# Convolution on three engines: GpSimd makes three units of four products instead of four of three, and TensorE sums 22 units a batch in a new order

## The chip, the cores and the metric

The kernel runs on one core of a Trainium2 chip. The metric is the device time of one execution in microseconds (us). The engines are TensorE (PE in the profile), VectorE (DVE), ScalarE (ACT), GpSimd (POOL) and SyncE (SP).

## The reference

The kernel computes two transformer-like layers on an input of 8 x 512 x 128. The change touches only the first part of the first layer, a dynamic convolution over 31 taps whose weights are computed from the data:

```python
avg = jnp.cumsum(x, axis=1) / jnp.arange(1, l + 1, dtype=x.dtype)[None, :, None]
ci = avg.reshape(b, l, H, d).transpose(0, 2, 1, 3).reshape(b * H, l, d)
pc = ci @ W_pe + b_pe
dyn, gate = (pc[..., :K], pc[..., K:])
energy = stt + jax.nn.sigmoid(gate) * dyn
w = jax.nn.softmax(energy, axis=-1)
...
for kk in range(K):
    out = out + w[:, :, kk:kk + 1] * padded[:, kk:kk + l, :]
conv_loc = ...
v = conv_loc @ W_fc.T + residual
```

After it come a layer normalisation, a feed-forward block with 4-bit quantised weights, a test-time-training attention and a mixture of experts. They are the same before and after.

## The kernel before, in words

There are NB = 8 batches of L = 512 tokens and D = 128 channels. A tile is 128 x 512 float32. The stage with the convolution runs from about 37 to 295 us of the span, one batch after the other, with the weights of batch b + 1 computed while batch b is summed.

**Products and units.** A product is one tap times its weight, a tile of 128 x 512. VectorE makes NDVE = 19 of the 31 (line 1829), from the window in SBUF and the weight in PSUM, and each is a unit of its own. GpSimd makes NPOOL = 12 (line 936), both inputs in SBUF, and adds PT = 3 of them into a unit (line 943): four units a batch. TensorE adds all 23 units in a PSUM bank, each by a product with the identity, which is two matmul records of line 1405 for a unit. VectorE's units lie in 7 buffers, GpSimd's in 3.

**Order.** No scheduler is at work: each engine's order in a batch is a string. In that of TensorE (line 207) v is a unit of VectorE and p one of GpSimd; F1 turns the next batch's tokens (line 1321), F2 turns the averages back (1327), G0 to G3 are the matmuls for dyn and gate (1337, 1338), H0 to H3 turn the energies (1346), B1 and B2 finish the batch before (1356, 1362). VectorE's string is `t scan t t scale t t t pr0 t t t t pr1 res mx0 t pr2 t t t mx1 t pr3 t t mx2 t mx3 t quant sum`: t is a product, mx3 needs H3, "quant" is a slice of other work that is done beside the batches (the layer normalisation's factors in batch 0; the quantised weights of the later block in batches 1 to 5, lines 578 to 600, two of whose instructions, 595 and 597, fall in batch 4; none in batches 6 and 7), "sum" is the weights' sum and its reciprocal (1798, 1800), "scan" is the cumulative sum of the next batch (1773). After the scan GpSimd makes the average (line 886), on which F2 waits. ScalarE takes the exponentials (line 1095), the last of them after mx3.

**GpSimd.** For each batch it waits for the four exponentials, makes its first product, then the next batch's average, then the other products and the additions, and at the end adds beta to a tile of X (`x_beta`, line 915, both inputs in SBUF). Only then does it come to the next batch's first product. In the last batch there is no next batch to prepare.

Of the kernel before, what the change touches and what calls it, by code (L numbers as in the profile page):

```python
# [33 lines left out]
def build(nc, L0_attn_x, L0_attn_W_pe, L0_attn_b_pe, L0_attn_stt_energy, L0_attn_W_fc, L0_attn_gamma,  # L34
# [18 lines left out]
    with ExitStack() as ctx:  # L53
# [42 lines left out]
        def view(at, *shape, dt=None):  # L96
            n = int(np.prod(shape))
            v = arena[:, at:at + n]
            if dt is not None:
                v = v.bitcast(dt)  # L100
            if len(shape) == 1:
                return v
            names = "abcdef"[:len(shape)]
            return v.rearrange(f"p ({' '.join(names)}) -> p {' '.join(names)}",
                               **{n: s for n, s in zip(names[1:], shape[1:])})
# [33 lines left out]
        cvs = view(o + 2 * L, L)  # L139
        cvT = view(o + 3 * L, L)  # L140
        o += 4 * L
        NV, NU, PT = 7, 3, 3
        prodv = view(o, NV, L)
        o += NV * L
        prodp = view(o, NU, L)
# [58 lines left out]
        res_ready = signal("res_ready")  # L204


        PE_ORDER = "F1 v v v F2 G0 v B1 v G1 v B2 v H0 G2 v p v H1 G3 v v p H2 v v v H3 v p v v v p v".split()
        DVE_ORDER = "t scan t t scale t t t pr0 t t t t pr1 res mx0 t pr2 t t t mx1 t pr3 t t mx2 t mx3 t quant sum".split()
        ACT_ORDER = "w1 rows sig0 cvT en0 w2 sig1 en1 sig2 en2 sig3 en3 exp0 exp1 exp2 exp3 w0 xn".split()
        assert PE_ORDER.count("v") == DVE_ORDER.count("t") == NDVE and PE_ORDER.count("p") == NPU and PE_ORDER[-1] == "v"  # L210

# [1099 lines left out]
        def _(pe):  # L1311
# [65 lines left out]
            for b in range(NB):  # L1377
                more, first = b + 1 < NB, True
                for at_, what in enumerate(PE_ORDER):
                    kind, g = what[0], int(what[1]) if len(what) > 1 else 0  # L1380
# [12 lines left out]
                    elif kind in "vp":  # L1393
                        last = at_ == len(PE_ORDER) - 1
                        if kind == "v":
# [944 lines left out]
```

## Time and profile before

| | |
|---|---|
| median of 3 runs | 1450.8 us (1448.94 to 1450.99) |
| the profiled execution | 1447.38 us, span 1445.6 us |
| PE, DVE, POOL busy over the span | 80%, 65%, 35% |
| VectorE's products (L1829) | 152, mean 676 ns |
| GpSimd's products (L936) and additions (L943) | 96, mean 1194 ns; 64, mean 1271 ns |
| TensorE's records for units (L1405) | 368, busy 172.7 us |

The shares are means over the whole kernel, of which the convolution is less than a fifth; what bounds it is read from its own stretch. The columns of PEclk give the clock that TensorE was granted, as a share of 2.4 GHz: 1.00 is 2.4 GHz, 0.50 is 1.2 GHz, and a value between is a stretch with both.

### The profile page before, as it was taken

The page shows a single profiled execution, that of the slowest core. Times are in us where ns is not written, and L with a number is a line of the kernel's source. Part 1 is how long each engine was busy: PE and PEld are TensorE (multiplying, and loading weights), DVE is VectorE, ACT ScalarE, POOL GpSimd, SP SyncE. Part 2 cuts the span into 40 slices and gives each one's busy share as a digit, 9 for nine tenths or more (in the row PEclk, how much of TensorE's full clock was granted, in tenths as well). Part 3 has the DMA queues.
Part 4 walks back from the last instruction along what each step waited for, and adds up shares of the span by engine and source line. Part 5 has one row for each costly group of instructions (what it writes and reads, how often), then busy time and mean ns, then how long its engine had stood idle before and what let it go on. Part 6 is the DMA issues. An engine that isn't in the chain of part 4 may idle for free.

```text
span 1445.6 us, 16560 instructions
## 1 busy us (share of the span) xinstructions
PE 1162.2 (80%) x4825; PEld 691.3 (48%) x4825; DVE 943.4 (65%) x2037; ACT 447.0 (31%) x844; POOL 507.3 (35%) x461
## 2 busy tenths in 40 slices
PE   3899999914756744899999889999988997399990
PEld 2444444402435522455555645555565665277770
DVE  5788888775679798576677466776744665323324
ACT  3544544235333322121221322121233232233340
POOL 4778888932235247200000000000000466245551
PEclk9899999966978775899999999999999998599995
DMA  4311222000000004100019000000000112434415
GB/s 136 109 57 57 73 68 77 7 0 1 1 0 0 1 7 165 40 22 15 22 51 382 15 8 22 15 22 16 6 15 7 47 50 70 124 88 126 111 46 184
DMA packets 60188, 81.82 MB, mean 57 GB/s; under 512 B 8620, under 2 KB 34622, under 8 KB 59617
## 3 DMA queue, kind: packets, MB, share of 16 engines
q1 hardware_dynamic: 55201, 72.54, 16.0%
q0 software_dynamic: 4672, 8.55, 1.9%
q8 instruction: 27, 0.44, 0.1%
q14 instruction: 32, 0.26, 0.1%
q10 hardware_dynamic: 256, 0.03, 0.0%
HBM read 33.77 MB, written 31.99 MB: 45 GB/s over the span
## 4 chain that ended last, share of the span: by engine, by line
PE 64%; DVE 18%; issue 7%; POOL 4%; ACT 4%; DMA 2%; SPq 1%; DVEq 0%; POOLq 0%; ACTq 0%
PE banks L1516 45%; PE banks L1405 7%; PE banks L1551 2%; PE banks L1337 2%; PE banks L1338 2%; PE banks L1493 1%; DVE arena L1990 1%; DVE X L1878 1%; PE banks L1346 1%; DVE arena L682 1%; POOL arena L936 1%; DVE arena L1798 1%; DVE q_small L649 1%; ACT XN L1158 1%; POOL arena L943 1%
## 5 line engine op out<-in xcount | busy, mean ns | idle before, releaser
L1516 PE MATMUL banks<-arena 128*128 128x128 f32 (+4 forms) x1516 | 392.2, 397 | 7.6 <-DVE arena L2084 4.5
L1516 PEld LDWEIGHTS banks<-arena 128*128 128x128 f32 (+1 forms) x1516 | 209.4, 191 | 89.3 <-issue 61.5
L1405 PE MATMUL banks<-arena,ident 128*128 128x512 f32 x368 | 172.7, 601 | 10.8 <-DVE arena L1829 9.8
L1022 POOL IOTA arena<- 128x32 f32 x1 | 0.2, 204 | 508.5 <-DVE ttt_val_w L2091 508.5
L2029 DVE TENSOR_TENSOR arena<-banks,arena 128x512 f32<-128x512 f32 x64 | 44.3, 692 | 133.2 <-ACT arena L1228 133.2
L936 POOL TENSOR_TENSOR arena<-arena 128x512 f32<-128x512 f32 x96 | 112.2, 1194 | 14.8 <-ACT arena L1095 14.8
L1054 POOL DMA_INDIRECT expert_out_scratch<-arena x80 | 80.5, 1006 | 97.0 <-DVE arena L2286 76.0
L1405 PEld LDWEIGHTS banks<-arena,ident 128*128 128x128 f32 x368 | 67.1, 192 | 87.5 <-issue 64.4
L1829 DVE TENSOR_TENSOR arena<-arena,banks 128x512 f32<-128x512 f32 x152 | 96.2, 676 | 0.5 <-PE banks L1405 0.5
L1231 ACT ACTIVATE arena<-banks 128x512 f32<-128x512 f32 x64 | 38.2, 597 | 145.4 <-PE banks L1551 145.4
L943 POOL TENSOR_TENSOR arena<-arena 128x512 f32<-128x512 f32 x64 | 81.3, 1271 | 5.0
L1516 PEld LDWEIGHTS banks<-ttt_proj_w,arena 128*128 128x128 f32 x512 | 66.6, 191 | 32.0 <-ACT arena L1231 30.0
L1234 ACT ACTIVATE arena<-banks 128x128 f32<-128x128 f32 x64 | 17.8, 278 | 200.5 <-PE banks L1569 200.5
L1026 POOL DMA_INDIRECT expert_in_scratch<-arena,put_at x64 | 62.7, 979 | 34.5 <-issue 18.9
L1306 ACT ACTIVATE arena<-banks,b_s 128x410 f32<-128x410 f32 (+1 forms) x96 | 57.2, 603 | 51.7 <-PE banks L1516 44.9
L1516 PE MATMUL banks<-ttt_gate_w,arena 128*128 128x512 f32 x128 | 66.5, 601 | 8.2 <-DMA arena<-k_scratch 7.4
L1516 PE MATMUL banks<-ttt_proj_w,arena 128*128 128x128 f32 x512 | 67.7, 275 | 1.4 <-ACT arena L1231 1.4
L1516 PE MATMUL banks<-ttt_val_w,arena 128*128 128x512 f32 x128 | 66.4, 601 | 0.0
L1516 PE MATMUL banks<-ttt_proj_wT,arena 128*128 128x512 f32 x128 | 65.6, 594 | 0.7 <-ACT arena L1234 0.7
L2033 DVE TENSOR_TENSOR arena<-arena,banks 128x512 f32<-128x512 f32 x64 | 44.1, 689 | 6.6 <-DVE arena L2029 1.2
L1551 PEld LDWEIGHTS banks<-ident,arena 128*128 128x128 f32 x256 | 26.8, 141 | 44.6 <-DVE arena L2033 38.8
L1432 PE MATMUL banks<-ident,arena 128*128 128x128 f32 x32 | 5.6, 305 | 52.2 <-POOL arena L971 52.2
(316 smaller groups left out, 2145.3 us busy)
## 6 DMA issues: line engine op xcount, KB each, us to landing
arena<-arena SPq DMA_DIRECT2D x64, 224.0 KB
arena<-expert_in_scratch SPq DMA_DIRECT2D x16, 580.5 KB
expert_in_scratch<-arena SPq DMA_DIRECT2D x4, 1225.5 KB
expert_in_scratch<-arena SPq DMA_DIRECT2D x5, 967.5 KB
arena<-kT_scratch SPq DMA_DIRECT2D x16, 256.0 KB, 2.7
arena<-k_scratch SPq DMA_DIRECT2D x16, 256.0 KB, 2.7
arena<-in_L_ffn_W_dram SPq DMA_DIRECT2D x16, 256.0 KB, 3.1
arena<-expert_out_scratch SPq DMA_DIRECT2D x8, 512.0 KB, 7.1
```

What stands on the lines that cost most here:

```text
L936: pool.tensor_tensor(out=by_heads(dst), in0=window(b, k), in1=ws[:, b % 2, :, k:k + 1].to_broadcast([P, HT, HD]), op=ALU.mult).then_inc(po ...
L943: ins = pool.tensor_tensor(out=unit, in0=unit, in1=ptmp[:, i, :], op=ALU.add)
L1026: pool.indirect_dma_start(out=buf_dram, out_offset=bass.IndirectOffsetOnAxis(ap=put_at[:, a:a + 1], axis=0), in_=XR[:, a // TOPK, :], in_o ...
L1054: pool.indirect_dma_start(out=y_dram, out_offset=bass.IndirectOffsetOnAxis(ap=y_at[0:r, s, j:j + 1], axis=0), in_=yo[0:r, b, j % 4, :], in ...
L1231: nc.scalar.activation(hT[:, q, :], bank[2][:], ACT.Copy).then_inc(tt["hT"].sem, tt["hT"].unit)
L1306: nc.scalar.activation(hE[:, c, at:at + w], bank[2 + q][:, 0:w], ACT.Gelu_apprx_tanh, bias=b1_s[:, s, c:c + 1]).then_inc(ex["gelu"].sem, e ...
L1405: m = nc.tensor.matmul(bank[ACC[b % 2]][:], ident[:], src, start=first, stop=last)
L1516: return nc.tensor.matmul(out_, lhsT, rhs, start=start, stop=stop)
L1551: t = nc.tensor.transpose(bank[2][:, x * P:(x + 1) * P], t_h[:, q, x * P:(x + 1) * P], ident[:])
L1829: nc.vector.tensor_tensor(by_heads(prodv[:, n % NV, :]), window(b, k), bank[WB[q % 2]][:, (k - lo) * HT:(k - lo + 1) * HT].unsqueeze(2).to ...
L2029: TT(t_s[:, q, :], bank[0][:], t_sig[:, q, :], ALU.mult).then_inc(tt["s"].sem, tt["s"].unit)
L2033: TT(t_h[:, q, :], t_s[:, q, :], bank[1][:], ALU.mult).then_inc(tt["h"].sem, tt["h"].unit)
```

## The change

GpSimd's 12 products of a batch are grouped into three units of four instead of four units of three. The additions into units go from 8 to 9 a batch, TensorE's units from 23 to 22, and there is one more scratch tile for products. TensorE's string is written anew for three p.

```diff
@@ -139,7 +139,7 @@
-        NV, NU, PT = 7, 3, 3
+        NV, NU, PT = 7, 3, 4
@@ -204,7 +204,7 @@
-        PE_ORDER = "F1 v v v F2 G0 v B1 v G1 v B2 v H0 G2 v p v H1 G3 v v p H2 v v v H3 v p v v v p v".split()
+        PE_ORDER = "F1 v v v F2 G0 v B1 v G1 v B2 v H0 G2 v v p H1 G3 v v H2 v v v p H3 v v v v p v".split()
```

On TensorE, from G3 of a batch to the next batch's F1, the difference reads as follows; L1338 is the end of G3, the two L1346 are H2 and H3, L1321 is F1.

```order
 L1337 MATMUL banks<-arena,w_dyn 128x512
 L1338 MATMUL banks<-arena,w_gate 128x512
-L1405 MATMUL banks<-arena,ident 128x512 x3
-L1346 MATMUL banks<-ident,arena 128x128 x4
-L1405 MATMUL banks<-arena,ident 128x512 x3
-L1346 MATMUL banks<-ident,arena 128x128 x4
-L1405 MATMUL banks<-arena,ident 128x512 x7
+L1405 MATMUL banks<-arena,ident 128x512 x2
+L1346 MATMUL banks<-ident,arena 128x128 x4
+L1405 MATMUL banks<-arena,ident 128x512 x4
+L1346 MATMUL banks<-ident,arena 128x128 x4
+L1405 MATMUL banks<-arena,ident 128x512 x6
 L1321 MATMUL banks<-ident,XN 128x128 x4
```

H2 stands one unit earlier, H3 where it was (16 units of the batch ahead of it, both times), and behind H3 there are six units instead of seven.

On GpSimd, the end of a batch, its x_beta (L915) and the start of the next, before:

```order
L936 TENSOR_TENSOR arena<-arena 128x512 [waits summed_p]
L936 TENSOR_TENSOR arena<-arena 128x512
L936 TENSOR_TENSOR arena<-arena 128x512 [waits pprod]
L943 TENSOR_TENSOR arena<-arena 128x512 [waits pool_step] x2
L915 TENSOR_TENSOR X<-X,beta 128x512 [waits ln_out,consts_in]
L936 TENSOR_TENSOR arena<-arena 128x512 [waits summed_p,shifted_in1,e_exp]
L886 TENSOR_TENSOR arena<-arena,inv_count 128x512 [waits back_mm,gates,scanned]
```

and of the change (the first batch's end, where the unit's buffer was never used, so that summed_p isn't waited for):

```order
L936 TENSOR_TENSOR arena<-arena 128x512 x3
L936 TENSOR_TENSOR arena<-arena 128x512 [waits pprod]
L943 TENSOR_TENSOR arena<-arena 128x512 [waits pool_step] x3
L915 TENSOR_TENSOR X<-X,beta 128x512 [waits ln_out,consts_in]
L936 TENSOR_TENSOR arena<-arena 128x512 [waits summed_p,shifted_in1,e_exp]
L886 TENSOR_TENSOR arena<-arena,inv_count 128x512 [waits back_mm,gates,scanned]
```

A unit has four products and three chained additions, and x_beta and the next batch's first product stand behind one addition more than before. The instructions of VectorE and ScalarE and their order are the same.

## Rows read from the trace of the kernel before

**Rows 1.** The chain that ended last, end of batch 4: start us, length us, what
```profile
198.70 1.28 DVE arena L595
...
200.00 2.20 DVE arena L597
202.20 2.14 DVE arena L1798
...
205.38 1.21 DVE arena L1773
```

**Rows 2.** TensorE's timeline there: start us, us, line, operation [idle before <-releaser]
```profile
196.52 6.17 PE L1405 MATMUL banks<-arena,ident 128*128 128x512 f32 x14
202.53 0.60 PE L1321 MATMUL banks<-ident,XN 128*128 128x128 f32 x4
205.52 1.12 PE L1405 MATMUL banks<-arena,ident 128*128 128x512 f32 x2 [2.38 <-DVE arena L1829]
```

**Rows 3.** TensorE's timeline: its pauses after the ends of batches 0 to 3
```profile
73.78 1.12 PE L1405 MATMUL banks<-arena,ident 128*128 128x512 f32 x2 [0.93 <-DVE arena L1829]
...
106.71 1.13 PE L1405 MATMUL banks<-arena,ident 128*128 128x512 f32 x2 [1.25 <-DVE arena L1829]
...
138.54 1.12 PE L1405 MATMUL banks<-arena,ident 128*128 128x512 f32 x2 [0.15 <-DVE arena L1829]
...
171.45 1.13 PE L1405 MATMUL banks<-arena,ident 128*128 128x512 f32 x2 [1.19 <-DVE arena L1829]
```

**Rows 4.** GpSimd's timeline, end of batch 4
```profile
194.59 2.62 POOL L943 TENSOR_TENSOR arena<-arena 128x512 f32<-128x512 f32 x2
197.18 1.27 POOL L915 TENSOR_TENSOR X<-X,beta 128x512 f32<-128x512 f32 x1
198.84 2.15 POOL L936 TENSOR_TENSOR arena<-arena 128x512 f32<-128x512 f32 x1 [0.39 <-ACT arena L1095]
```

**Rows 5.** The chain through GpSimd in the last batch
```profile
264.78 3.41 POOL arena L936 x3
...
268.25 1.28 POOL arena L943
...
269.61 1.28 POOL arena L943
270.88 3.36 POOL arena L936 x3
```

**Rows 6.** GpSimd's timeline ahead of it
```profile
263.11 1.27 POOL L915 TENSOR_TENSOR X<-X,beta 128x512 f32<-128x512 f32 x1
```

**Rows 7.** TensorE's timeline, last wait of the stage
```profile
289.04 1.98 PE L1405 MATMUL banks<-arena,ident 128*128 128x512 f32 x4 [1.04 <-POOL arena L943]
```

**Rows 8.** VectorE's timeline, end of batch 0
```profile
68.51 1.08 DVE L531 TENSOR_TENSOR rs<-rs 128x24 f32<-128x24 f32 x1
```

**Rows 9.** GpSimd's timeline, end of batch 0
```profile
68.39 1.16 POOL L936 TENSOR_TENSOR arena<-arena 128x512 f32<-128x512 f32 x1 [0.26 <-ACT arena L1095]
```

**Rows 10.** VectorE's timeline, end of batch 3
```profile
165.75 0.75 DVE L590 TENSOR_SCALAR arena<-arena 128x1152 int32<-128x1152 int32 x1
166.54 1.60 DVE L592 TENSOR_SCALAR arena<-arena 128x1152 f32<-128x1152 f32 x1
```

**Rows 11.** Busy time by stretch: us, PE, PEld, DVE, ACT, POOL, PEclk, DMA, GB/s
```profile
203.00:208.00 5.00, 2.04 (x6) 0.78 (x5) 4.96 (x7) 0.00 (x0) 1.33 (x1) 1.00 0.00 0
293.00:297.00 4.00, 1.16 (x8) 0.97 (x8) 1.86 (x7) 2.07 (x3) 0.00 (x0) 1.00 0.01 2
297.00:300.00 3.00, 0.00 (x0) 0.00 (x0) 2.29 (x12) 1.61 (x7) 0.14 (x1) 0.52 0.00 0
805.00:809.00 4.00, 1.41 (x4) 0.38 (x2) 0.00 (x0) 3.10 (x8) 0.00 (x0) 1.00 0.25 66
809.00:812.50 3.50, 3.16 (x15) 3.17 (x16) 1.34 (x8) 2.94 (x6) 0.00 (x0) 0.51 0.00 0
```

**Rows 12.** TensorE's timeline, a pause in a later stage
```profile
809.34 0.59 PE L1516 MATMUL banks<-gsm,ones 128*128 128x3 f32 x2 [2.92 <-ACT arena L1244]
```

## The prediction

> **What bounds the stage now.** I read the chain that ended last first, then the timelines of TensorE, VectorE and GpSimd for one batch's end, because the page's shares are means over a kernel of which this stage is a fifth. Through most of a batch, from F2 to H3, the chain lies on TensorE, which works without a pause. Behind H3 it leaves TensorE. At the end of batch 4 it runs over VectorE's extra work and its sums, 198.70, 200.00 and 202.20, to the scan at 205.38 [rows 1]. TensorE meanwhile adds its seven units, from 196.52 to the turn at 202.53, and then stands still for 2.38 us until VectorE's first product of the next batch [rows 2]. The same pause is 0.93, 1.25, 0.15 and 1.19 us after batches 0 to 3 [rows 3]; after batch 5 it is like that after batch 2. So from H3 to the next batch's start VectorE is the bound and TensorE waits for it, six times out of six. At the seventh change of batch the chain goes over to GpSimd: its first product of batch 7 starts at 264.78, and from there it is the bound until TensorE takes its last unit at 289.04, having waited 1.04 us for it [rows 5, 7].
>
> **TensorE's saved unit.** Seven units take 202.53 - 196.52 = 6.01 us, 0.86 each [rows 2]. One less in each batch is 0.86 us less work ahead of the pause, and 16 units stand ahead of H3 as before. So nothing behind H3 starts earlier; each pause becomes 0.86 us longer. H2 one unit earlier can give nothing either, for the last exponential hangs on H3. Term: 0. If the pause were not there it would be worth 7 x 0.86 = 6.0 us.
>
> **GpSimd's ninth addition.** In a unit of three, products take 3 x 1.12 us plus 0.1 (264.78 to 268.25), a chained addition comes 1.36 us after the last (268.25 to 269.61), and the next unit starts 1.27 us on, at 270.88 [rows 5]: 6.1 us, and by the last unit's hand-over at 289.04 (24.2 for four) 6.06. A unit of four is one product (1.12) and one chained addition (1.36) more, 8.54. Three of them are 25.6 us, against 24.2: 1.4 us more a batch. In batches 0 to 5 the third unit is ready in time: at the end of batch 4 the fourth ended at 194.59 + 2.62 = 197.21 [rows 4], the third will end at 198.6, and TensorE asks for it four units behind H3, at 196.52 + 4 x 0.86 = 199.96. The average, which is on the path, also isn't late, since GpSimd waits for the scan. But in the last batch all of it is on the path. x_beta of batch 6 started at 263.11 and took 1.27 [rows 6]; it will start at 264.5, end at 265.75, and the first product of batch 7 comes then and not at 264.78: 1.0 us late. Three units instead of four add 1.4. **Term: +2.4 us** (at least 1.4, if the exponentials come so late that x_beta hides).
>
> **A collision on VectorE.** x_beta now falls at another moment. At the end of batch 4 it will run from 198.6 to 199.8, and VectorE wants its first extra instruction, L595, at 198.62 to 198.70 [rows 1, 4]. The trace shows that some instructions of the two engines don't run at the same time. L531 of 24 elements took 1.08 us while GpSimd's product ran from 68.39 to 69.55 [rows 8, 9]. L592 took 1.60, where L590 of the same size took 0.75 [rows 10]. L597 took 2.20 beside 1.28 for L595, while GpSimd's product took 2.15 where it has a mean of 1.19 [rows 1, 4]. VectorE's products, with one input in PSUM, show nothing of it. What has come first goes first, and the other waits until it is done. So L595 will wait for x_beta's end, 1.1 to 1.2 us, and L597 for the product behind it, as it does now. The same holds for batches 2, 3 and 5, where VectorE's extra work starts at the same point, and for batches 0 and 1, where x_beta moves and the product behind it, later by 1.0, runs into a small instruction that it missed before. Each is on VectorE's path and so on the kernel's: 1.1 us, six times, 6.6 at most. The lower bound is 0: x_beta comes only some 0.05 us ahead of VectorE, and if it comes behind, only GpSimd waits. I take 1.1, the nearer row being a full wait. A batch that TensorE goes through slowly (below) escapes it, since VectorE's work then comes later and GpSimd's doesn't; I count it in two and a half of six batches. **Term: +2.7 us.**
>
> The Trainium skill (GPSIMD Engine Reference, Specifications) says that GpSimd's interfaces to SBUF are shared with VectorE, and that they contend where a VectorE instruction has two inputs in SBUF or is in a mode that uses both ports. The trace agrees: L531, L592 and L597 are such, L1829 isn't. By the rule the collision is a full wait wherever the two meet; without it, the sum would be 2.7 us less.
>
> **TensorE's clock.** The granted clock has two levels here, 2.4 and 1.2 GHz. It fell after TensorE stopped at 295 (1.00 in 293 to 297, 0.52 in the next three us), and after a pause of 2.92 us in a later stage it was 0.51 for the next 3.5 us, though TensorE was at work in 3.16 of them [rows 11, 12]. It held, at 1.00 from 203 to 208, through the pause of 2.38 us, and through all shorter ones of this stage [rows 2, 3, 11]. With 0.86 for the unit, and 1.1 where the collision comes, the pauses are 2.9, 3.1, 2.1, 3.2 and 4.3 us after batches 0 to 4 with the collision, and 1.8, 2.1, 1.0, 2.1 and 3.2 without. I take it that the clock falls at those near 3 us or more and half of the time at 2 us. A fall costs half of the time that TensorE then works slowly, and TensorE is the path there: 3.5 us of it are 1.7, and up to twice that where the pause goes on. I reckon 1.9 for one. Falls and collisions take turns, since after a fall the next pause lacks the collision: some three and a half falls in six changes of batch. **Term: +6.6 us** (0 to 11).
>
> In the last batch the pause ahead of GpSimd's last unit was 1.04 us [rows 7]; TensorE is now done 0.9 to 1.7 us earlier and the unit comes 2.4 later, so it is 4 to 5 us. A fall is all but sure, and what is behind it, two units [rows 7] and then some twenty short matmuls, runs partly at half speed. The two units alone cost 1.7 more. **Term: +2.0 us** (0 to 2.6).
>
> **Sum.** 2.4 + 2.7 + 6.6 + 2.0 = 13.7 us on the profiled execution's 1447.4: 1461. The runs shown have a median of 1450.8, 3.4 us more than that execution; a part of that may be falls of the clock after the pause of 2.38 us, which that execution was spared and others not. Those I must not count twice; from the median I get 1450.8 + 13.7 less some 1.5, 1463. I put down 1462.
>
> **Rivals.** (a) *No collision*, x_beta just misses VectorE. Then pauses are 1.8, 2.1, 1.0, 2.1, 3.2: two falls and a half, one of which the runs of before have too: 2.4 + 2.0 + 3 = +7, 1458. For it: the margin of 0.05 us. Against: the queue on GpSimd has x_beta waiting already when the addition ahead of it ends. (b) *The clock holds everywhere*, as it did at 2.38 us. Then with all collisions it is 2.4 + 6.6 = +9, 1460; without them +2.4, 1453, which is hardly to be told from no change. (c) *Many falls with long slow stretches*, each 2.5 to 3 us: +19, 1470. (d) *Faster*: TensorE's seven units are the bound after all, for instance because VectorE's wait for its buffers holds it up and the earlier end frees them. Then 6.0 are won and 2.4 lost at the end: 1447. It decides if the pauses of rows 3 are gone in most batches; the profile shows one behind every batch that I looked at, long or short, and it ends each time with a product of VectorE.
>
> **Chances.** Forecast, 1462 (1457 to 1468): 0.56. (a): 0.15. (b) with collisions 0.07, without 0.09. (c): 0.09. (d): 0.04. The range takes the forecast, (a) and (b) with collisions whole and part of (c): 1454 to 1469. 0.2% is 2.9 us, about what can be told from no change. Slower is the forecast, (a), (c) and most of (b): 0.87. Same: 0.09. Faster: 0.04.
>
> **What would show it.** In the profile of the changed kernel: L943 x72 instead of 64, L1405 x352 instead of 368; the pauses ahead of the first L1405 of a batch longer by 0.86 and more; L595, L587, L600 or a small instruction near them at 2.2 to 2.5 us instead of 1.3; the granted clock at 0.5 in some stretches between 70 and 260; TensorE's last wait for GpSimd 4 us or more, with a clock below 1 behind it; GpSimd's last unit 2.4 us later against its first exponential. If the pauses are not longer by the unit, my reading of who waits is wrong. If the clock is 1.00 from 50 to 290, the largest term is gone, and the time is near 1456.

## The result, and the profile after

The changed kernel takes 1462.91 us (median of 6 runs, 1461.43 to 1463.79), the kernel before 1450.33 us beside it (6 runs, 1447.1 to 1452.42). The ratio is 1.0084, with a 95% interval of 1.0074 to 1.0095: slower by 0.8%. The profiled execution took 1461.78 us, against 1447.38 for that of before.

The page of the changed kernel, its span and the group of TensorE's units (line, engine, operation, form, count, then busy us, mean ns, idle before and who ended it), and GpSimd's additions in a table by line of the stage:

```profile
span 1460.0 us, 16536 instructions
...
L1405 PE MATMUL banks<-arena,ident 128*128 128x512 f32 x352 | 173.6, 626 | 18.0 <-DVE arena L1829 13.7
```

```profile
L943 POOL TENSOR_TENSOR arena<-arena 128x512 f32<-128x512 f32 x72 | 91.5, 1271 | 5.6
```

352 records instead of 368 and 72 additions instead of 64, as the diff has it. Yet TensorE's fewer units are busy for longer (173.6 us against 172.7) at a mean of 626 ns against 601, and it waited 18.0 us ahead of them against 10.8. Both, the slower units and the longer waits, are seen in the timeline of TensorE at the changes of batch (start us, length us, line, operation, count, [idle before it, and until what]):

```profile
72.42 0.66 PE L1321 MATMUL banks<-ident,XN 128*128 128x128 f32 x4 [1.95 <-ACT XN L1069]
74.00 4.39 PE L1405 MATMUL banks<-arena,ident 128*128 128x512 f32 x6 [0.93 <-DVE arena L1829]
...
107.66 4.63 PE L1405 MATMUL banks<-arena,ident 128*128 128x512 f32 x6 [2.12 <-DVE arena L1829]
...
140.54 1.12 PE L1405 MATMUL banks<-arena,ident 128*128 128x512 f32 x2 [1.11 <-DVE arena L1829]
...
174.43 1.12 PE L1405 MATMUL banks<-arena,ident 128*128 128x512 f32 x2 [3.07 <-DVE arena L1829]
...
210.19 4.57 PE L1405 MATMUL banks<-arena,ident 128*128 128x512 f32 x6 [3.24 <-DVE arena L1829]
...
243.06 1.12 PE L1405 MATMUL banks<-arena,ident 128*128 128x512 f32 x2 [1.16 <-DVE arena L1829]
...
296.96 3.78 PE L1405 MATMUL banks<-arena,ident 128*128 128x512 f32 x4 [3.91 <-POOL arena L943]
```

The pauses that answer to [rows 2, 3] are 0.93, 2.12, 1.11, 3.07 and 3.24 us (before: 0.93, 1.25, 0.15, 1.19, 2.38), with 1.16 us behind batch 5 (before: 0.15); that of the last batch [rows 7] is 3.91 us instead of 1.04. The first of them is misleading: 1.95 us of waiting stand just ahead of it, before the turn at 72.42. And what follows a pause is slow: six records took 4.63 and 4.57 us, where at full speed two (1.12) and four (1.98) with a wait of 0.58 between them make 3.7. The busy times by stretch, with the granted clock in the third column from the end, say why:

```profile
105.50:107.70 2.20, 0.08 (x2) 0.04 (x1) 2.17 (x4) 0.00 (x0) 0.00 (x0) 1.00 0.00 0
107.70:111.30 3.60, 3.60 (x5) 1.19 (x6) 3.60 (x6) 0.00 (x0) 2.49 (x2) 0.53 0.00 0
176.10:179.60 3.50, 3.46 (x4) 1.40 (x5) 2.97 (x5) 0.00 (x0) 3.50 (x4) 0.51 0.00 0
...
210.20:213.70 3.50, 3.50 (x4) 1.26 (x5) 3.50 (x6) 0.00 (x0) 2.37 (x2) 0.51 0.00 0
293.00:295.60 2.60, 0.05 (x1) 0.00 (x0) 0.00 (x0) 0.00 (x0) 2.48 (x2) 1.00 0.00 0
295.60:302.40 6.80, 5.44 (x13) 3.27 (x14) 0.69 (x1) 0.00 (x0) 2.48 (x2) 0.50 0.00 0
```

Behind four of the six pauses (the first stretch, from 74 us on, is seen above by its 4.39 us) the clock was at 1.2 GHz (0.50 to 0.53) although TensorE then worked with hardly a pause; I call this a slow stretch, and its beginning a fall of the clock. In the last batch the clock fell while TensorE still waited, at 295.6. In the kernel before it was 2.4 GHz from 45 to 297 us, in the execution profiled.

VectorE's and GpSimd's timelines at the ends of batches 0 and 3:

```profile
67.58 0.34 DVE L531 TENSOR_TENSOR rs<-rs 128x24 f32<-128x24 f32 x1
67.95 1.20 DVE L533 TENSOR_TENSOR rs<-rs,ve 128x24 f32<-128x24 f32 x1
69.18 1.07 DVE L535 TENSOR_SCALAR rs<-rs 128x24 f32<-128x24 f32 x1
...
167.71 1.78 DVE L590 TENSOR_SCALAR arena<-arena 128x1152 int32<-128x1152 int32 x1
169.52 1.60 DVE L592 TENSOR_SCALAR arena<-arena 128x1152 f32<-128x1152 f32 x1
```

```profile
67.83 1.28 POOL L915 TENSOR_TENSOR X<-X,beta 128x512 f32<-128x512 f32 x1
69.05 1.17 POOL L936 TENSOR_TENSOR arena<-arena 128x512 f32<-128x512 f32 x1
...
167.59 1.28 POOL L915 TENSOR_TENSOR X<-X,beta 128x512 f32<-128x512 f32 x1
168.83 1.68 POOL L936 TENSOR_TENSOR arena<-arena 128x512 f32<-128x512 f32 x1
```

L533 and L535 take 0.18 us each in the kernel before; here the one waits for x_beta and the other for the product behind it. L590 took 0.75 us in [rows 10] and takes 1.78, that is until 0.6 us after the end of x_beta. L592 waits for the product, as before.

The last batch, in the chain that ended last, answers to [rows 5, 6, 7]:

```profile
270.16 1.24 POOL X L915
271.39 4.47 POOL arena L936 x4
...
275.93 1.28 POOL arena L943
...
277.29 1.29 POOL arena L943
...
278.65 1.27 POOL arena L943
279.92 4.48 POOL arena L936 x4
...
296.96 3.78 PE banks L1405 x4
300.74 1.89 PE banks L1418 x9
...
305.65 0.70 DVE XN L1811
```

GpSimd's x_beta now lies on the chain, since the product behind it, at 271.39, waits for nothing else. A unit takes 8.53 us (271.39 to 279.92). From the last unit's arrival to the residual (L1811) it is 8.7 us, against 6.0 before (289.04 to 295.04).

**Where the time went.** The starts of the scans (L1773) divide the stage. Their distances were 32.62, 32.93, 31.86, 32.88, 34.07 and 31.86 us, and are 33.24, 33.66, 32.87, 33.89, 35.76 and 32.87. Batch 3 lost 1.0 in its collision, and batches 1, 2, 4 and 5, which begin with a slow stretch, lost 0.7, 1.0, 1.7 and 1.0. Batch 0 lost 0.6: L531, L533 and L535 take 1.2 us more in sum than before, but the last maximum ahead of them (L1791) comes 24.7 us behind the first scan and not 25.3. From the last scan to L1811 it was 57.80 us and is 62.73, 4.9 more. The first scan itself starts 0.4 us earlier, L1811 comes at 305.65 instead of 295.04: **10.6 us**. Neither the 0.4 us nor the earlier maximum is won by the change: the clock was at 1.2 GHz until 44.5 us in the one execution and until about 43 in the other, and the first scan lies anywhere between 39.7 and 41.0 us in the fourteen profiles. The rest of the difference of the two profiled executions (14.4) lies in later stages, whose code and order are the same: from L1811 to the end it is 1150.6 us in the one and 1154.3 in the other, and between 1150.7 and 1154.9 in the twelve below. The execution profiled of before stands at the low end of that. The clock has a part in this too: TensorE's 4031 records there are busy for 910.8 us instead of 905.0, VectorE's instructions for no longer than before (713.7, 714.3), and from 293 to 300 us behind L1811 the granted clock is 0.50 in the changed kernel and 1.00 in the kernel before. It isn't scatter alone: the five profiles that reach L1811 after 301 us have 1154.4 to 1154.9 us, those that reach it by 295.1 us have 1150.6 to 1152.3. Why is not shown.

### The profile page after: what moved, and what is told of

It reads as the page before. It is cut to its first block, busy times and chain, and to the rows that moved or that the text cites. A ratio compares the mean times of both kernels' runs of the same rounds, so it can differ in the third digit from the quotient of the medians.

```text
span 1460.0 us, 16536 instructions
## 1 busy us (share of the span) xinstructions
PE 1168.5 (80%) x4809; PEld 693.3 (47%) x4809; DVE 944.4 (65%) x2037; ACT 446.2 (31%) x844; POOL 519.4 (36%) x469
## 4 chain that ended last, share of the span: by engine, by line
PE 63%; DVE 17%; issue 7%; POOL 6%; ACT 4%; DMA 2%; SPq 1%; DVEq 0%; POOLq 0%; ACTq 0%
PE banks L1516 45%; PE banks L1405 6%; PE banks L1551 2%; POOL arena L936 2%; PE banks L1337 2%; PE banks L1338 2%; POOL arena L943 2%; PE banks L1493 1%; DVE arena L1990 1%; DVE X L1878 1%; DVE arena L682 1%; DVE arena L1798 1%; DVE q_small L649 1%; ACT XN L1158 1%; PE banks L1346 1%
## 5 line engine op out<-in xcount | busy, mean ns | idle before, releaser
L1405 PE MATMUL banks<-arena,ident 128*128 128x512 f32 x352 | 173.6, 626 | 18.0 <-DVE arena L1829 13.7
L936 POOL TENSOR_TENSOR arena<-arena 128x512 f32<-128x512 f32 x96 | 112.2, 1198 | 12.5 <-ACT arena L1095 12.5
L1405 PEld LDWEIGHTS banks<-arena,ident 128*128 128x128 f32 x352 | 66.2, 199 | 95.1 <-issue 60.1
L1829 DVE TENSOR_TENSOR arena<-arena,banks 128x512 f32<-128x512 f32 x152 | 96.0, 675 | 0.0
L943 POOL TENSOR_TENSOR arena<-arena 128x512 f32<-128x512 f32 x72 | 91.5, 1271 | 5.6
L1026 POOL DMA_INDIRECT expert_in_scratch<-arena,put_at x64 | 62.7, 979 | 34.2 <-DVE put_at L2191 17.8
L1780 DVE SCALAR_TENSOR_TENSOR arena<-banks,b_dyn,arena 128x512 f32<-128x512 f32 x32 | 24.0, 750 | 39.2 <-ACT arena L1083 39.1
L1551 PEld LDWEIGHTS banks<-ident,arena 128*128 128x128 f32 x256 | 27.2, 142 | 44.5 <-DVE arena L2033 38.5
```

Source lines behind the costliest of these rows:

```text
L936: pool.tensor_tensor(out=by_heads(dst), in0=window(b, k), in1=ws[:, b % 2, :, k:k + 1].to_broadcast([P, HT, HD]), op=ALU.mult).then_inc(po ...
L943: ins = pool.tensor_tensor(out=unit, in0=unit, in1=ptmp[:, i, :], op=ALU.add)
L1026: pool.indirect_dma_start(out=buf_dram, out_offset=bass.IndirectOffsetOnAxis(ap=put_at[:, a:a + 1], axis=0), in_=XR[:, a // TOPK, :], in_o ...
L1405: m = nc.tensor.matmul(bank[ACC[b % 2]][:], ident[:], src, start=first, stop=last)
L1551: t = nc.tensor.transpose(bank[2][:, x * P:(x + 1) * P], t_h[:, q, x * P:(x + 1) * P], ident[:])
L1829: nc.vector.tensor_tensor(by_heads(prodv[:, n % NV, :]), window(b, k), bank[WB[q % 2]][:, (k - lo) * HT:(k - lo + 1) * HT].unsqueeze(2).to ...
```

## The experiments

Each is set against runs of the kernel before that were made beside it, with medians of 1449.99 (experiments 1 to 4), 1450.01 (5 to 8) and 1449.11 us (9 to 12). Medians below, with the lowest and the highest run, and the ratio to before with its 95% interval; L1811 is the start of the last residual in the profiled execution, which marks the end of the stage more sharply than the whole time does (before 295.04, changed kernel 305.65). An edit shifts the numbers of the lines behind it: TensorE's units are L1405 before and L1407 to L1429 in the experiments, VectorE's products L1829 and L1831 to L1853. L1811 stands for the same instruction throughout.

### 1. x_beta elsewhere, in the changed kernel

```diff
+                        if u == 0 and i == 0 and b:
+                            x_beta(b - 1)
...
-                x_beta(b)
+            x_beta(NB - 1)
```

> The changed kernel with x_beta of a batch made behind the next batch's first product, where GpSimd stands idle until the scan. My theory (pauses of TensorE with falls of its clock, collisions of x_beta and the product behind it with VectorE's extra work, a later last unit): the collisions go and the last batch's first product is no longer late; the falls of the clock stay in part, with pauses of 1.8 to 3.2 us. 1460 us, 2.5 to 3 below the changed kernel, and no VectorE instruction between 67 and 70 or L590 longer than before. Rival (collisions are all of the loss): 1452. Rival (collisions cost nothing, the clock is all): 1462, as the changed kernel.

1461.55 us (1459.42 to 1462.48), ratio 1.0083 (1.0067 to 1.0099), L1811 at 304.40: the time is the second rival's, though the profile shows the collisions and not their absence. L590 is back at 0.75, but the product and x_beta behind it now meet small instructions: L533 took 1.08, L535 1.18 and L580 1.28 us, where they take 0.2. And in the last batch x_beta of batch 6 stands between the first and the second product: the last unit was taken 54.3 us behind the last scan, where it had been 54.0. The clock fell behind three changes of batch, and the first of these stretches lasted 7 us, not 3.4; batch 1 took 36.1 us from scan to scan, 3.2 more than before. The collisions had only been moved. What it tells of their price came from the next.

### 2. The clock held, in the changed kernel

```diff
+                    if at_ == 1 and FILL[b]:
+                        if b >= 2:
+                            pe.wait_ge(conv_out.sem, conv_out.at(b - 1))
+                        fill(ACC[b % 2], FILL[b])
+                    if at_ == last_p and not more and FILL_LAST:
+                        pe.wait_ge(conv_out.sem, conv_out.at(b))
+                        fill(ACC[(b + 1) % 2], FILL_LAST)
```

with FILL = 0, 1, 2, 1, 2, 3, 1, 0 and FILL_LAST = 4. A filler is one multiplication of the size of a unit, into a bank that is free then.

> The changed kernel with idle multiplications on TensorE (identity by a constant tile, result not used) in the pauses between batches (0, 1, 2, 1, 2, 3, 1 units of 0.86 us) and four ahead of the last GpSimd unit, so that the clock holds. My theory: the granted clock is 1.00 from 45 to 300, the 2.7 us behind the last unit come back, but without slow stretches every batch meets the collision, so that the rest hardly changes: 1460. Rival (the clock is all): 1452 or 1453. Rival (the clock is nothing): 1463 or more.

1459.21 us (1458.88 to 1460.33), ratio 1.0068 (1.0053 to 1.0083), L1811 at 303.66. The clock was 1.00 but for one slow stretch at 143 to 146 us, and from the last unit to L1811 it is 6.0 us again. VectorE's timeline, where no batch ahead of them was slow, and GpSimd's at the second of these places:

```profile
135.43 2.39 DVE L587 TENSOR_TENSOR arena<-WNc,q_small 128x1152 f32<-128x1152 f32 x1
...
202.86 2.41 DVE L595 TENSOR_TENSOR arena<-arena 128x1152 f32<-128x1152 f32 x1
...
238.00 2.41 DVE L600 TENSOR_TENSOR arena<-arena,q_small 128x1152 f32<-128x1152 f32 x1
```

```profile
202.79 1.27 POOL L915 TENSOR_TENSOR X<-X,beta 128x512 f32<-128x512 f32 x1
204.01 2.28 POOL L936 TENSOR_TENSOR arena<-arena 128x512 f32<-128x512 f32 x1
```

Now L587, L595 and L600 take 2.4 us and not 1.35, three full waits for x_beta that the changed kernel, whose batches 2, 4 and 5 ran slowly, hardly had (L587 1.45, L595 1.35, L600 1.50). Holding the clock gave back some 1 us a batch and took it again: slow stretches and collisions do stand in for each other.

### 3. Both edits together

The diffs of experiments 1 and 2 in one kernel.

> Both edits at once: x_beta moved, and idle multiplications in the pauses. My theory: the pauses are filled, the collisions gone, and what is left is the ninth addition in the last batch: before plus 1.3, 1451 to 1452. Rival (the nine additions of each batch hold up the path by themselves, or the saved unit was worth something): not between 1450.5 and 1453.

1454.36 us (1453.29 to 1455.79), ratio 1.0033 (1.0019 to 1.0048), L1811 at 300.93. Eight of the 12 us are gone, but three more than expected remained, and the time lies where the rival has it. The profile shows where they are: L533, L535 and L580 are as in experiment 1, there are slow stretches at 73 and 111 us (the first pause lies ahead of the turn, the fillers behind it), and x_beta of batch 6 is in the last batch's way, 1.3 us. So this edit doesn't take away what it was meant to, and can't decide; experiment 9 does it better.

### 4. One unit more, in the kernel before

The filler of experiment 2 in the kernel before, one in each of batches 1 to 7:

```diff
+            FILL, FILL_LAST = [0, 1, 1, 1, 1, 1, 1, 1], 0
```

> The kernel before with one unit of idle work (0.86 us) more on TensorE between a batch's last unit and the next one's first, at all seven changes of batch: the opposite of the unit saved. My theory (TensorE has 0.15 to 2.4 us to spare there): only the pauses of 0.15 us are too short, so plus 0.7 at two or three places, less what a better held clock gives back: 1450.5 to 1452.5. Rival (TensorE is the bound there, and a unit is worth 0.86 a batch): 1456.

1450.09 us (1447.15 to 1452.04), ratio 1.0003 (0.9992 to 1.0015), L1811 at 294.52. TensorE's timeline at three changes of batch:

```profile
106.20 1.13 PE L1418 MATMUL banks<-arena,ident 128*128 128x512 f32 x2 [0.38 <-DVE arena L1842]
...
139.78 1.98 PE L1418 MATMUL banks<-arena,ident 128*128 128x512 f32 x4 [0.17 <-DVE arena L1842]
...
205.01 1.13 PE L1418 MATMUL banks<-arena,ident 128*128 128x512 f32 x2 [1.52 <-DVE arena L1842]
```

A unit more of work in seven batches cost nothing: the pauses of [rows 2, 3] are shorter by 0.86, and where there were 0.15 the wait of 0.6 behind the next unit shrank to 0.17. The unit that the change saves was worth nothing there. (No run takes a unit from TensorE with nothing else changed.)

### 5. The kernel before with fillers

```diff
+            FILL, FILL_LAST = [0, 1, 1, 0, 1, 2, 0, 0], 0
```

> The kernel before with idle multiplications only where it pauses for over 0.86 us (1 unit behind the first turn in batches 1, 2 and 4, 2 in batch 5). My theory: the clock never falls between 45 and 295, which it does in part of the runs of before at the pause of 2.4 us; 0.5 to 1 below before, 1449.5. Rival (the clock doesn't matter there): as before, 1450.3.

1447.50 us (1446.81 to 1453.6), ratio 0.9990 (0.9977 to 1.0003). The median is lower by 2.5, and eleven of the twelve runs lie between 1446.8 and 1448.3, but the interval holds no change too. Inconclusive.

### 6 and 7. The last batch and the others apart

```diff
-        NPU = NPOOL // PT
+        PT_OF = [4, 4, 4, 4, 4, 4, 4, 3]
+        UNITS = [sum(NPOOL // PT_OF[i] for i in range(b)) for b in range(NB + 1)]
```

with TensorE's order chosen by the batch; experiment 7 has PT_OF = 3 in the first seven batches and 4 in the last.

> Three units of four in batches 0 to 6, but four units of three in the last batch, with TensorE's order of before there. My theory: the last batch's longer sums (1.3) and the fall of the clock ahead of the last unit (2.7) go, the late start (0.9) and the 6 us of the first seven batches stay: 4 below the changed kernel, 1459. Rival (the loss is in the first batches only): 1462.

1461.05 us (1460.32 to 1464.62), ratio 1.0084 (1.0064 to 1.0103), L1811 at 305.14.

> The reverse: four units of three in batches 0 to 6 as before, three of four in the last batch. My theory: before plus 1.3 plus the fall of the clock behind a pause of some 3 us (1 to 2.7): 1453.5 to 1454.5. Rival: as before, 1450.3.

1454.99 us (1453.36 to 1457.73), ratio 1.0036 (1.0023 to 1.0049), L1811 at 299.37.

The reverse cost 5.0 us, half a microsecond more than the range expected, and the other gave back only 2 and not 4, which is nearer to its rival. In experiment 6 the last batch took 60.4 us from the last scan to L1811 instead of 62.7: the longer sums are gone, but with the late start TensorE still waited for the last unit, and the clock fell all the same:

```profile
297.45 3.47 PE L1408 MATMUL banks<-arena,ident 128*128 128x512 f32 x4 [2.32 <-POOL arena L945]
```

The batches ahead of the last were slower than in the changed kernel: batches 1 to 4 took 35.1, 33.5, 33.9 and 36.2 us from scan to scan, 2.5 more in sum, with slow stretches of some 7 us behind the first and the fourth change of batch instead of 3.4. The number and length of slow stretches change from one execution to the next. Experiment 7 shows the end as forecast, and something that I had not: its timelines of TensorE at the last unit and at the starts of batches 2 and 5, and the clock in batch 2:

```profile
291.81 3.54 PE L1408 MATMUL banks<-arena,ident 128*128 128x512 f32 x4 [3.24 <-POOL arena L945]
```

```profile
105.49 1.12 PE L1408 MATMUL banks<-arena,ident 128*128 128x512 f32 x2 [1.25 <-DVE arena L1832]
...
205.99 4.64 PE L1408 MATMUL banks<-arena,ident 128*128 128x512 f32 x6 [2.38 <-DVE arena L1832]
```

```profile
104.00:107.00 3.00, 1.37 (x5) 0.31 (x3) 2.96 (x5) 0.00 (x0) 0.36 (x1) 1.00 0.00 0
107.40:110.60 3.20, 3.20 (x4) 1.17 (x5) 2.73 (x5) 0.00 (x0) 3.12 (x4) 0.50 0.00 0
```

The wait for the last unit is 3.24 us and the two units take 3.54 instead of 1.98. From the last scan to L1811 it is 60.7 us, 2.9 more than before: 1.35 for the units of four and 1.56 for the fall. But batch 2 starts as in the kernel before, with a pause of 1.25 us, and the clock fell behind it; so does batch 5, with the pause of 2.38 us behind which it had held. Up to there this kernel's work is that of the kernel before, so that one has very likely such falls too, in some executions; its profiled one had none.

### 8. The order alone

```diff
-... H1 G3 v v p H2 v v v H3 v p v v v p v
+... H1 G3 v v H2 v v v p H3 v p v v v p v
```

> The kernel before with H2 one unit earlier, nothing else: the order's part of the change. My theory: H3 stands where it stood, so nothing moves: 1450.3 within 0.1%. Rival (an earlier third maximum lets VectorE on sooner): 0.35 a batch, 2 us in all, 1448.

1450.31 us (1447.42 to 1452.27), ratio 1.0004 (0.9993 to 1.0016), L1811 at 294.96. H2 one unit earlier does nothing.

### 9. Both edits, done better

```diff
+                def between(b):
+                    if 1 <= b < NB - 1:
+                        pool.wait_ge(e_sum.sem, e_sum.at(b))
+                        x_beta(b - 1)
+                    if b + 1 < NB:
+                        average(b + 1)
...
+            x_beta(NB - 2)
+            x_beta(NB - 1)
```

`between` stands behind the first product. FILL = 0, 2, 2, 1, 2, 3, 1, 0, the two of batch 1 ahead of the turn, and FILL_LAST = 4.

> The changed kernel with x_beta of a batch held back until VectorE has made the next sum of weights (then nothing of VectorE with two SBUF inputs runs until the scan), the last two at the stage's end, and idle multiplications in the pauses, in the first one ahead of the turn. My theory: no collisions but those of GpSimd's first product, no falls of the clock between 45 and 295, and of the change only the ninth addition in the last batch is left: before plus 1.3 to 2, 1451.5 to 1452. Rival (the three longer units or the buffers hold up TensorE in each batch): 1454 and more.

1451.52 us (1447.72 to 1453.64), ratio 1.0014 (1.0004 to 1.0024). Its busy times by stretch, in one row for 50 to 295 us, and L1811 at 294.75:

```profile
50.00:295.00 245.00, 237.13 (x741) 115.79 (x739) 197.65 (x307) 106.97 (x158) 213.34 (x176) 1.00 0.19 55
```

The clock was 1.00 throughout, and the units of four are in place with all their nine additions. The scans are 32.2, 32.9, 31.8, 32.9, 34.1 and 31.8 us apart, as before the change or less. From the last scan to L1811 it is 59.15 us, 1.35 more than before: the three longer units. In this batch-by-batch comparison neither execution has a fall of the clock, so the 1.35 us are the price of the nine additions. What is left of 12 us in the whole time is 2 (2.4 by the medians); that includes what the fillers may win over the kernel before, which has none.

### 10 and 11. Is there more to be had from it?

The kernel before with x_beta held back in the same way and the first product of batches 1 to 6 behind the average; experiment 11 has fillers as well (0, 1, 1, 0, 1, 1, 0, 0).

```diff
+                first_product = b == 0
+                if not first_product:
+                    between(b)
```

> The kernel before (units of three) with GpSimd's first product of batches 1 to 6 behind the average and x_beta held back until the sum of weights is made, the last two at the stage's end. If waits of VectorE for GpSimd lie on the path, those that the kernel before has go too: L531 (0.9), L592 (0.85) and L597 (0.85) back to their own length, minus 2.6 us: 1447.4. Rival (VectorE's length there isn't on the path): 1450.

1446.84 us (1445.12 to 1450.16), ratio 0.9979 (0.9968 to 0.9989), L1811 at 292.39. VectorE's timeline at the ends of batches 3 and 4:

```profile
164.06 0.76 DVE L592 TENSOR_SCALAR arena<-arena 128x1152 f32<-128x1152 f32 x1
```

```profile
196.69 1.36 DVE L597 TENSOR_TENSOR arena<-arena 128x1152 f32<-128x1152 f32 x1
```

L592 takes 0.76 instead of 1.60 us and L597 1.36 instead of 2.20, and L531 0.18. The kernel before itself had paid for three such meetings, and without them it is 2.3 us faster by the medians: the version that beats both kernels. TensorE's timeline at the start of batch 5 shows what this version still pays in some executions:

```profile
201.37 1.12 PE L1416 MATMUL banks<-arena,ident 128*128 128x512 f32 x2 [1.55 <-DVE arena L1840]
203.07 3.49 PE L1416 MATMUL banks<-arena,ident 128*128 128x512 f32 x4 [0.58 <-DVE arena L1840]
```

The clock fell behind a pause of 1.55 us, and the batch took 33.4 us instead of 31.9.

> The same with idle multiplications on TensorE in four pauses (1 unit in batches 1, 2, 4 and 5). My theory: as the one without, less what falls of the clock cost in part of its runs: 1446.5 to 1447, and less scatter. Rival (the clock is nothing in the short pauses): as the one without.

1446.78 us (1446.00 to 1447.83), ratio 0.9983 (0.9974 to 0.9993). The same median; its 12 runs lie within 1.8 us, where those without fillers have 5.0. That fits a clock which falls in some runs, as it did in the profile of experiment 10; the median doesn't show it.

### 12. GpSimd late, TensorE as before

```diff
+                pool.wait_ge(pprod.sem, pprod.at((b + 1) * NPU))
+                pool.tensor_tensor(out=ptmp[:, 0, :], in0=ptmp[:, 0, :], in1=ptmp[:, 1, :], op=ALU.add).then_inc(pool_step.sem, pool_step.unit)
+                step_done()
                 x_beta(b)
```

> The kernel before with one addition more on GpSimd (to a scratch tile, after a batch's last unit) ahead of x_beta: GpSimd as late as in the changed kernel, TensorE with its 23 units and the old order. My theory: VectorE's extra work waits for x_beta as in the changed kernel, 0.6 to 1.2 us at six changes of batch, the last batch starts 1.0 late, and the longer pauses let the clock fall at two or three places: 1457 to 1459. Rival (the loss comes from TensorE's order and missing unit): 1450 to 1451.

1455.81 us (1451.33 to 1459.12), ratio 1.0040 (1.0027 to 1.0053), L1811 at 301.32. Lateness of GpSimd alone, with 23 units and the old order, costs 6.7 us, so the rival is out as the account of the whole loss. It is about half of it: the other half comes with the units of four and the unit less on TensorE, which lengthens the pauses by 0.86, and no run divides these two outside the last batch. And it is less than I said, and VectorE's and GpSimd's timelines at the end of batch 2 show why:

```profile
136.03 1.35 DVE L587 TENSOR_TENSOR arena<-WNc,q_small 128x1152 f32<-128x1152 f32 x1
```

```profile
134.67 1.28 POOL L949 TENSOR_TENSOR arena<-arena 128x512 f32<-128x512 f32 x1
136.03 2.48 POOL L915 TENSOR_TENSOR X<-X,beta 128x512 f32<-128x512 f32 x1
```

Here both x_beta and L587 start at 136.03; VectorE goes first, L587 takes its 1.35 us, and it is x_beta that takes 2.48. Of six collisions one was left, in batch 0; the rest of the loss is two slow stretches between batches and a last batch that starts 1.0 late and has one of its own. The order of arrival decides, on less than 0.1 us: in experiment 2 x_beta came 0.07 us ahead of L595 and VectorE paid, here in batch 3 it came 0.02 us behind L590 (167.92, 167.90) and took 1.86 us itself.

## Why the prediction was right

**The saved unit: 0.** Right. Experiment 4 adds one and loses nothing; the order's part is nothing (experiment 8). The pauses grew by 0.86 and more, as said (the first one as 1.95 us ahead of the turn).

**GpSimd's ninth addition: +2.4 us.** Right in kind and size. x_beta and the first product of batch 7 come 0.9 late against the last scan (28.5 us behind it, not 27.5), and the three units take 25.6 us (271.39 to 296.96), where the four took 24.3: 2.2 in all. Experiment 9, which hides x_beta, has only the units' 1.35 us left.

**Collisions: +2.7 us.** The mechanism is shown: each full wait is 0.9 to 1.1 us (L533, L535, L590 in the changed kernel; L587, L595, L600 in experiment 2), and only instructions of the kind named take part; VectorE's products have 675 ns, where they had 676. I had counted two and a half; there were two, in batches 0 and 3, worth 1.2 and 1.0 us by VectorE's rows. That a meeting costs a full wait is what these rows show; the section of the Trainium skill that the prediction names says that the two engines contend, not for how long. That collisions stand in for slow stretches is shown by experiment 2. The rival (a), VectorE first by a hair, was not what the change did, but experiment 12 is that case.

**Falls of the clock: +6.6 us.** The term with the wrong size. I said three and a half at 1.9 us; there were four, behind pauses of 1.95 and 0.93 (on both sides of a turn), 2.12, 3.07 and 3.24 us, and they cost 4.4 together, 1.1 each. In the 3.4 us of a slow stretch TensorE loses 1.7, but in three of the four the slow work takes up a wait for VectorE of 0.6 us that was there before (six records in 4.39, 4.63 and 4.57 us, for 3.7 with that wait in them); only the one that began behind this wait cost the full 1.7. The pauses fit where each is taken with or without its collision: those without it (2.1, 1.0, 3.2) at the ends of batches 1, 2 and 4, those with it at the ends of batch 0 (2.9, measured 1.95 + 0.93) and batch 3 (3.2, measured 3.07). The 3.1 of the prediction should have been 3.2 by its own terms. That the clock falls near 3 us and half of the time at 2 was a guess, and the runs don't bear it out as a rule: it fell behind 1.25 us (experiment 7) and held behind 2.38 (before).

**The last wait: +2.0 us.** The wait was 3.91 us, just short of the 4 to 5 foreseen, and cost 2.7, a little over my upper end of 2.6. Fillers take it away (experiments 2 and 9), and it appears by itself in experiment 7.

**The sum.** Measured in the stage, the terms are 0, 2.2, 2.2, 4.4 and 2.7: 11.5 us, less the 0.9 by which the changed kernel's execution was quicker ahead of the end of batch 0, makes the 10.6. Forecast were 13.7. That 1462 is so close to 1462.9 is luck: what the falls of the clock fell short was made up by later stages, for which the prediction had no term and which take 1150.6 us in the profiled execution of before and 1154.3 in that of the change. I had put a part of the gap between the profiled execution of before and the median down to falls at the pause of 2.38 us. Experiment 7 has such a fall, and in experiments 4, 5 and 8, which differ little from the kernel before, the later stages take 0.2 to 1.7 us more than in that execution; how the gap divides isn't shown, as no execution of it near the median was profiled.

## What to carry to other kernels

Work taken from an engine that waits at that place gains nothing and may cost, since a longer pause can bring down TensorE's clock: look first at who ends the pause, then at what its length starts. An elementwise instruction added to GpSimd is paid for by VectorE when it moves GpSimd's next instruction onto one of VectorE's with two inputs in SBUF, or onto a tensor_scalar there; find a stretch where VectorE has none, as here between the sum of weights and the scan, and hold it back until then by a semaphore that exists already. And when two losses stand in for each other, taking away one shows little: take both.

## What the runs showed of the hardware

**VectorE and GpSimd take turns, in order of arrival.** A GpSimd product or addition of 128 x 512 with both inputs in SBUF (1.1 to 1.3 us) holds up a tensor_tensor or a tensor_scalar of VectorE in SBUF until it has ended, be it 24 elements long (L533, 1.20 us instead of 0.18), and is held up by it in turn (x_beta 2.48 us instead of 1.27 behind L587, experiment 12). TENSOR_REDUCE was not held up (L1798 takes 2.21 us beside a product of GpSimd, at 137.15 in the changed kernel, and with GpSimd idle, at 103.31 in the one before), nor were the products with an input in PSUM (675 ns). Less than 0.1 us in arrival decides who pays (experiments 2 and 12).

**TensorE's clock can fall behind a pause of 1.25 us.** It did in experiment 7, in experiment 2 behind one of 1.19 and in experiment 10 behind one of 1.55, each with a second one of 0.6 close by. It did not in other executions behind the same pauses: 1.25 and 1.19 us in the profiled execution of before, and the one of 2.38 us there, behind which it fell in experiment 7. The Trainium skill (TensorE: Matmul & The Clock Gate, Why this matters for your kernels) tells to keep pauses of TensorE under some 3 us. The traces agree that long ones bring the clock down (3.24 and 3.91 us in the changed kernel), but here shorter ones were not safe either.
